# Loads issued earlier, values in blocks of two pairs, and bias rows moved to another batch, in a four-layer kernel

**Trace summary.** The page is one execution under the profiler, slowest core; times in us unless marked ns, Lnnn a source line. Parts: engine busy times, 40 slices in busy tenths (PEclk is TensorE's granted clock), DMA queues, the critical chain, the costliest instruction groups (busy, mean ns, idle before and its releaser), DMA issues. The chain is left out here.

```text
span 1415.3 us, 34451 instructions
## 1 busy us (share of the span) xinstructions
PE 1237.3 (87%) x12128; PEld 913.4 (65%) x12129; DVE 962.4 (68%) x2152; ACT 781.6 (55%) x2004; POOL 237.7 (17%) x249
## 2 busy tenths in 40 slices
PE   2979688946698999995699999999999999987998
PEld 1746455625477888884467777777777777754566
DVE  5744374457986656665677777777777777774988
ACT  2466336643585545542355555555555555653987
POOL 0234314441560222222000000000000000000000
PEclk9989988975999999998699999999999999996999
DMA  7411111110687868875300000000000000000000
GB/s 221 134 31 46 61 55 41 47 59 18 208 252 275 255 210 258 250 246 151 110 2 12 13 13 11 11 11 11 11 11 11 11 11 0 1 1 1 1 27 27
DMA packets 56664, 110.45 MB, mean 78 GB/s; under 512 B 5920, under 2 KB 32573, under 8 KB 56208
## 3 DMA queue, kind: packets, MB, share of 16 engines
q1 hardware_dynamic: 49984, 100.78, 21.7%
q0 software_dynamic: 6576, 8.29, 3.5%
HBM read 48.86 MB, written 16.58 MB: 46 GB/s over the span
## 5 line engine op out<-in xcount | busy, mean ns | idle before, releaser
L2112 ACT ACTIVATE m_xn<-psum 125x336 f32<-125x336 f32 x256 | 116.3, 454 | 113.9 <-PE psum L2028 113.9
L2104 ACT ACTIVATE m_w_lo<-psum,a_max 112x375 f32<-112x375 f32 x256 | 148.5, 580 | 6.9 <-DVE a_max L2167 6.9
L2028 PEld LDWEIGHTS psum<-ident,m_w_lo 112*125 112x125 f32 x768 | 114.9, 190 | 40.2 <-DVE m_w_lo L2177 15.0
L2028 PE MATMUL psum<-ident,m_w_lo 112*125 112x112 f32 x768 | 131.6, 280 | 8.6 <-DVE m_w_lo L2177 6.0
L1640 ACT ACTIVATE m_xn<-psum,m_b 128x128 f32<-128x128 f32 x280 | 80.0, 369 | 94.9 <-PE psum L1569 92.7
L2097 ACT ACTIVATE m_w_hi<-psum 128x375 f16<-128x375 f32 x128 | 62.7, 490 | 111.0 <-PE psum L2000 111.0
L2167 DVE TENSOR_REDUCE a_max<-psum 112x2 f32<-112x750 f32 x128 | 118.8, 929 | 4.9 <-PE psum L2017 4.6
L2177 DVE TENSOR_SCALAR m_w_lo<-m_w_lo,a_recips 112x375 f32<-112x375 f32 x256 | 113.0, 442 | 5.0
L2042 PE MATMUL psum<-m_xn,m_w_lo 125*64 125x112 f32 x1536 | 103.4, 270 | 6.4 <-DVE a_oT_lo L2212 4.6
L2042 PEld LDWEIGHTS psum<-m_xn,m_w_lo 125*64 125x64 f32 x1536 | 76.2, 138 | 43.3 <-issue 18.3
L851 ACT ACTIVATE a0h_p<-psum 125x896 f32<-125x896 f32 x96 | 86.1, 923 | 27.8 <-PE psum L941 27.3
(11 more groups left out here) (305 smaller groups left out, 3243.5 us busy)
## 6 DMA issues: line engine op xcount, KB each, us to landing
m_raw<-m_w_hi SPq DMA_DIRECT2D x18, 512.0 KB
m_raw<-m_w_lo SPq DMA_DIRECT2D x18, 512.0 KB
xT_hi<-m_w_hi SPq DMA_DIRECT2D x17, 512.0 KB
xT_lo<-m_w_lo SPq DMA_DIRECT2D x17, 512.0 KB
a0h_vb<-a_v SPq DMA_DIRECT2D x16, 421.9 KB
m_w_hi<-m_w_in SPq DMA_DIRECT2D x26, 256.0 KB, 3.8
m_w_lo<-m_w_in SPq DMA_DIRECT2D x26, 256.0 KB, 3.6
a0kv_ctx<-ctx_in SPq DMA_DIRECT2D x16, 375.0 KB, 7.7
```

Source lines behind the costliest of these rows:

```text
L2028: last = nc.tensor.transpose(ps_pt[:, t * NQ:(t + 1) * NQ], p[:, t * KW:(t + 1) * KW], g.ident[0:NQ, 0:NQ])
L2104: nc.scalar.activation(pf[h % P_BUFS][:, :], psum[0:NQ, h % 4, 0:NK], ACT.Exp, bias=neg_max[h // 2 % 4][:, h % 2:h % 2 + 1], accum_out=sum ...
L2112: nc.scalar.activation(pT[h % T_BUFS][:, :], ps_pt, ACT.Copy).then_inc(s["p_out"], 1)
```

**Old kernel.**

| | us |
|---|---|
| median of 3 runs (lowest, highest) | 1418.95 (1412.75, 1420.17) |
| profiled execution: its time, its span | 1417.06, 1415.3 |
| busy in the span: TensorE, VectorE, ScalarE, GpSimd | 1237.3, 962.4, 781.6, 237.7 |
| second attention, 36 us of its middle (896 to 932): TensorE busy, VectorE busy, ScalarE busy | 35.66, 26.41, 20.42 |
| last batch, 1262 to 1272: TensorE busy, VectorE busy | 7.86, 7.30 |
| mean granted TensorE clock of the profiled execution, of full speed | 0.942 |

**Task.**

```python
x = x + cross_attention_0(layernorm(x), ctx)   # Q, K l2-normalised; softmax; Wo; own layernorm
x = x + mixture(layernorm(x))                  # 8 experts, top 2, and a dense one: 256 -> 1024 -> 256
x = x + cross_attention_1(layernorm(x), ctx)   # w_q, w_kv, softmax(q k / 8) v, w_out, b_out
x = x + ffn_1(layernorm(x))                    # 256 -> 1024, rounded piecewise-linear gelu, -> 256

def cross_attention_1(query, context):
    q, (k, v) = query @ w_q, split(context @ w_kv)
    attn = softmax(einsum('bhqd,bhkd->bhqk', q, k) * 64 ** -0.5)
    return einsum('bhqk,bhkd->bhqd', attn, v) @ w_out + b_out
```

**Patch.** x is loaded in four parts of four batches, its statistics are taken as each part lands, and the first attention's weight loads are issued in that first block behind x. The experts' first loads move from the layernorm to the block of the first keys and values. Four contexts of the second half get buffers of their own and are loaded in the block of the first heads, ahead of that block's value loads. In the second attention the values of two pairs are computed together at every fourth step. The bias rows go from batch 15 (after odd steps 1 to 13) to batch 1 (steps 1, 5, 7, 9 and 13); the diff's loop counts them 0 to 4.

```diff
--- before.py
+++ after.py
@@ -47,6 +47,7 @@
 ROWS = HB * HD0
 UNITS = KT * G0
 HALF = BATCH // 2
+EARLY_RAWS = 4
 
 E, FF = 8, 1024
 NE = E + 1
@@ -132,7 +133,6 @@
         g.stats = sbuf(g, stack, "stats", [NQ, BATCH, 6])
         g.col = {n: sbuf(g, stack, "col_" + n, [NQ, BATCH]) for n in
                  ("sum", "dif", "m2", "mean", "d2", "veps", "var", "sd", "rstd")}
-        start(g)
         m = mixture_buffers(g, stack)
         attention0(g, "ln0", m)
         f = ffn1_buffers(g, stack)
@@ -168,15 +168,28 @@
     return sbuf(g, where, name + "_hi", shape, F16), sbuf(g, where, name + "_lo", shape, F16)
 
 
-def start(g):
+def start(g, s_w):
 
     nc = g.nc
-    s_x, s_ident = g.sem("x_loaded"), g.sem("ident_set")
+    s_ident, s_stats = g.sem("ident_set"), g.sem("x_measured")
+    s_x = g.x_loaded
     with g.block() as block:
         @block.sync
         def _(sp):
-            sp.dma_start(g.xs[:, :, :], g.x).then_inc(s_x, 16)
-            sp.wait_ge(s_x, 16)
+            for c in range(CHUNKS):
+                some = slice(c * CB, (c + 1) * CB)
+                sp.dma_start(g.xs[:, some, :], g.x[:, some, :]).then_inc(s_x[c], 16)
+            for dst, src in s_w.loads:
+                sp.dma_start(dst, src).then_inc(s_w.sem, 16)
+            for c in range(CHUNKS):
+                sp.wait_ge(s_x[c], 16)
+
+        @block.vector
+        def _(dve):
+            for b in range(BATCH):
+                dve.wait_ge(s_x[b // CB], 16)
+                nc.vector.bn_stats(g.stats[:, b, :], g.xs[:, b, :]).then_inc(s_stats, 1)
+            dve.wait_ge(s_stats, BATCH)
 
         @block.gpsimd
         def _(pool):
@@ -355,17 +368,21 @@
 
 
 
-def context_buffers(g, where, name, raws=2, again=None):
+def context_buffers(g, where, name, raws=2, again=None, early=()):
 
 
     c = Named()
     c.raws = raws
-    c.raw = [sbuf(g, where, f"{name}_ctx{u}", [P, 2, NK]) for u in range(raws)]
+    c.raw = [*early, *(sbuf(g, where, f"{name}_ctx{u}", [P, 2, NK]) for u in range(len(early), raws))]
     c.hi = [sbuf(g, where, f"{name}_ctx_hi{u}", [P, NK], F16) for u in range(2)]
     c.lo = [sbuf(g, where, f"{name}_ctx_lo{u}", [P, NK], F16) for u in range(2)]
     c.st = [sbuf(g, where, f"{name}_ctx_st{u}", [P, NK], F16) for u in range(2)]
-    c.loaded = again.loaded if again else [g.sem(f"{name}_ctx_loaded{u}") for u in range(raws)]
-    c.loads_done = 32 if again else 16
+    if raws > 2:
+
+        c.loaded = again.loaded if again else g.x_loaded + [g.sem(f"{name}_ctx_loaded{u}") for u in range(CHUNKS, raws)]
+        c.loads_done = [16 * ((b < CHUNKS) + (2 if again else 1)) for b in range(raws)]
+    else:
+        c.loaded = [g.sem(f"{name}_ctx_loaded{u}") for u in range(raws)]
     c.hi_done, c.lo_done, c.passed = (g.sem(f"{name}_ctx_{n}") for n in ("hi", "lo", "passed"))
     return c
 
@@ -383,7 +400,7 @@
         wait_apart(pool, c.loaded[u], (b - u) * 8 + 16, c.passed)
     else:
         raw = c.raw[b]
-        pool.wait_ge(c.loaded[b], c.loads_done)
+        pool.wait_ge(c.loaded[b], c.loads_done[b])
     for part, hi in enumerate((c.hi[u], c.st[u])):
         g.nc.gpsimd.tensor_copy(hi[:, :], raw[:, part, :]).then_inc(c.hi_done, 1)
 
@@ -422,6 +439,7 @@
         first = ExitStack()
         with first, ExitStack() as tmp:
 
+            g.x_loaded = [g.sem(f"x_loaded{c}") for c in range(CHUNKS)]
             c0, junk0 = keys_values_buffers(g, first, 0)
             raw_q, raw_o = (sbuf(g, tmp, "a0_raw_" + n, [P, DK, D]) for n in "qo")
             raw_0, raw_1 = (sbuf(g, tmp, f"a0_raw_kv{n}", [P, 2 * D]) for n in range(2))
@@ -435,14 +453,16 @@
                                (m.gamma, "ln_gamma", NQ), (a.beta, "ln_beta", NQ)):
                 loads.append((t[0:rows, :], w["L0_xattn_" + n].partition_broadcast(rows)))
             s_w = weight_loads(g, "a0_w", loads)
-            layernorm(g, ln, s_w, *c0.loads, *m.ahead)
+            start(g, s_w)
+            layernorm(g, ln, *c0.loads, measured=True)
             split_weights(g, "a0_w", s_w,
                          [(raw_q[:, :, :], [t[:, :, :] for t in a.wq]), (raw_o[:, :, :], [t[:, :, :] for t in a.wo]),
                           (raw_0[:, :], [t[:, :] for t in a.wkv0]), (raw_1[:, :], [t[:, :] for t in a.wkv1])])
-            attention0_keys_values(g, a, 0, c0, junk0)
-        attention0_heads(g, a, 0)
+            attention0_keys_values(g, a, 0, c0, junk0, m.ahead)
         with ExitStack() as tmp:
-            attention0_keys_values(g, a, 1, *keys_values_buffers(g, tmp, 1, c0))
+            early = [sbuf(g, tmp, f"a0kv1_early{u}", [P, 2, NK]) for u in range(EARLY_RAWS)]
+            attention0_heads(g, a, 0, [(c0.loaded[u], early[u], HALF + u) for u in range(EARLY_RAWS)])
+            attention0_keys_values(g, a, 1, *keys_values_buffers(g, tmp, 1, c0, early))
         attention0_heads(g, a, 1)
 
 
@@ -571,9 +591,9 @@
     return q
 
 
-def keys_values_buffers(g, where, half, again=None):
-
-    c = context_buffers(g, where, f"a0kv{half}", HALF, again)
+def keys_values_buffers(g, where, half, again=None, early=()):
+
+    c = context_buffers(g, where, f"a0kv{half}", HALF, again, early)
     c.loads = []
     for b in range(HALF):
         load = Named()
@@ -582,7 +602,7 @@
     return c, sbuf(g, where, f"a0kv{half}_junk", [P, D])
 
 
-def attention0_keys_values(g, a, half, c, junk):
+def attention0_keys_values(g, a, half, c, junk, ahead=()):
 
 
     nc, psum = g.nc, g.psum
@@ -604,9 +624,12 @@
         @block.sync
         def _(sp):
             if half:
-                for load in c.loads:
+                for load in c.loads[EARLY_RAWS:]:
                     for dst, src in load.loads:
                         sp.dma_start(dst, src).then_inc(load.sem, 16)
+            for load in ahead:
+                for dst, src in load.loads:
+                    sp.dma_start(dst, src).then_inc(load.sem, 16)
 
         @block.gpsimd
         def _(pool):
@@ -695,7 +718,7 @@
                 nc.scalar.activation(a.nq[:, :], a.ssq[:, :], ACT.Sqrt).then_inc(s_norm, 1)
 
 
-def attention0_heads(g, a, half):
+def attention0_heads(g, a, half, ahead=()):
 
 
 
@@ -750,6 +773,8 @@
                     wait(sp, s["pv"], b - 1)
                     sp.dma_start(vb[u][:, :, :], a.v[:, bass.ds(b * KT, KT), :]).then_inc(s["v"][u], 16)
 
+                for sem, dst, b in ahead:
+                    sp.dma_start(dst[:, :, :], g.ctx[b]).then_inc(sem, 16)
                 paired_loop(sp, body, HALF)
 
             @block.vector
@@ -2068,10 +2093,12 @@
                         if h % 2 == 0 and (more or h + 4 < H1):
                             scores(*following(b, u, h + 4))
 
-                        if h % 2 == 0 and h >= 4:
-                            values(b, u, (h - 4) // 2)
-                        elif h % 2 == 0 and not (isinstance(b, int) and b == 0):
-                            values(b - 1, 1 - u, HPAIRS - 2 + h // 2)
+                        if h % 4 == 2 and h > 2:
+                            for j in range((h - 6) // 2, (h - 6) // 2 + 2):
+                                values(b, u, j)
+                        elif h == 2 and not (isinstance(b, int) and b == 0):
+                            for j in range(HPAIRS - 2, HPAIRS):
+                                values(b - 1, 1 - u, j)
                         if h == Y_AT and not (isinstance(b, int) and b == 0):
                             project(b - 1, 1 - u)
                         if more:
@@ -2251,8 +2278,8 @@
                                 residual(b - 1, 1 - u)
                         if isinstance(b, int) and b == BATCH - 2 and h % 2 == 1:
                             ffn_lo(h // 2)
-                        if not more and h % 2 == 1:
-                            bias_rows(h // 2)
+                        if isinstance(b, int) and b == 1 and h in (1, 5, 7, 9, 13):
+                            bias_rows((1, 5, 7, 9, 13).index(h))
                     if not more:
                         o_lo(b, 1)
                         residual(b, u)
```

**After the run.** Run time went down by 0.9%.

The changed kernel takes 1405.97 us (median of 6 runs, 1404.2 to 1408.46) against 1418.68 before (1412.51 to 1420.88): 12.7 us less, a ratio of 0.991 with a 95% interval of 0.989 to 0.993. The forecast was 1403, in a range of 1395 to 1412. The profiled executions have spans of 1402.1 and 1415.3 us.

| reached at, us | before | after | lead |
|---|---|---|---|
| split of the first weights begins | 32.2 | 25.2 | 7.0 |
| first product of the second keys and values | 178.0 | 167.8 | 10.2 |
| router, first product | 330.2 | 320.1 | 10.1 |
| second attention, first transpose | 715.2 | 708.4 | 6.8 |
| second attention, last residual | 1287.4 | 1275.6 | 11.8 |

The account below looks back on a forecast made before the run. It took no engine as full where the change acts, except TensorE in the second attention (35.66 of 36 us). Terms -6.2 - 4.7 - 4 - 3 + 1.5 + 0.5 = -15.9 us, from 1418.95 to about 1403, range 1395 to 1412.

Parts of the forecast that it names:

- The start: Before the split of the first weights: split at about 26 instead of 32.20, a gain of 6.2 us.
- Both steps: At the start: only the contexts' 7.65 us of issues stay in the block; statistics overlap x's landing but for 1.3 us.
- The second keys and values: Four contexts already there: the 3.75 us wait goes, and perhaps a microsecond of the slow stretch, a gain of 4.7 us.
- The microsecond I had added for a shorter slow stretch: Second keys and values: of some 5.5 us at the lower clock after TensorE's wait, perhaps a microsecond goes.
- The second attention's steady batches: Second attention: first values of every four pairs come a step later; most of 4.6 us waiting for o_lo goes, 4 us.
- the strongest way to a slower kernel: Second attention: double value blocks and bare steps open a 1.6 us wait in each of 16 batches, giving about 1429 us.
- The last batch: Bias rows delay normalised heads on VectorE; four TensorE waits sum to 3.6 us, of which 3 are taken back.
- The bias rows in batch 1: Second attention, batch 1: 6.5 us of VectorE work meet about 9.6 us of slack and cost about 1.5 us.
- The value loads behind four contexts: Value loads of the first heads stand behind four contexts, a cost of 0.5 us.

**Why the prediction was right, and where it was not.**

The direction was right and the time lies in the range (12.7 us gained, 15.9 forecast), in part because errors cancel: the steady loop and the start gave more than was counted, and a cost of about 4 us in the last two batches was left out. The main cause is the start, the largest single part: with it alone the kernel takes 1413.1 us instead of 1418.7, ratio 0.995 (0.993 to 0.998), and in the traces the first work on the weights begins at 25.2 us instead of 32.2. The other parts are read from traces and not from times of their own. Term by term:

- **The start, forecast 6.2 us, measured 7.0.** Both steps held. The block before the weights' split had ended when SyncE was through with its issues, and the statistics could overlap the loading of x. 31 issues in a row took SyncE 20.7 us (11.0 to 31.7), ended 2.8 us after the layernorm's last VectorE work and held the block open. With the weights' issues moved ahead of it the split follows that work, which ends at 24.8 instead of 28.95 us: 4.2 us earlier, where I had counted 3.3. I had left out that the last part of x is there 1.0 us sooner than the whole was. With x put back in one transfer the split came at 30.1 us, so loading x in parts is worth 4.9 us; the other 2.1 are the 2.8 of the issues, less 0.8 that the layernorm loses as its function table now loads inside its chain and a change of block stands there. Moving the experts' first loads out of the block was not needed: with them back in it the split came at 25.3. The Trainium skill, DMA: Bandwidth & Descriptors, under Issuing engines are not separate DMA queues, calls the sequencer's issue time usually small beside the transfer; that holds here for one context (0.96 us to issue, 7.7 us from issue to landing by the profile's page of the kernel before), but not for what 31 of them add up to.
- **The second keys and values, forecast 4.7, measured 3.4.** GpSimd's wait ahead of the first context went from 3.75 us, for its transfer, to 0.42 us, for none, and TensorE's from 8.40 to 5.05. With the start changed alone and no context loaded early TensorE stood 8.41 us, so the early contexts are the cause. The Trainium skill, DMA: Bandwidth & Descriptors, in Rules for kernel authors, says to issue a transfer early and to wait for it late, and these rows agree. The microsecond I had added for a shorter slow stretch did not come in the changed kernel's trace: after 5.05 us of idle time the products ran at the lower clock for 5.6 us, as long as after 8.40. In the six other traces it was 2.6 to 6.0 us and didn't go by the length of the wait (3.4 after 8.41, 2.6 and 6.0 after 5.04), so a single trace doesn't price it.
- **The second attention's steady batches, forecast 4 us, measured 5.9 from the residual of batch 0 to that of 13 (0.51 in a steady batch), by another reason than mine.** I had counted only the waits for the low halves of the outputs. Those went, but they are 0.37 us of a batch, and new waits for the normalised heads behind the steps left without values took 0.50 back, far less than the 1.6 us a batch that I had named as the strongest way to a slower kernel. What is left is TensorE's own time: two value blocks back to back take 1.30 us, apart 2 x 0.73. With two doublings in a batch instead of four, which frees the same waits, a batch took 35.56 us, between 35.77 and 35.26.
- **The last batch, forecast 3 us gained by the bias rows' going, measured 2.5 to 2.8, but the stretch became 1.6 us longer.** This is the step that failed, twice over. I had priced the doubled values only where TensorE is full, and in the last two batches they cost about 4 us. And the 3 us stood on a misread row: TensorE's wait of 1.27 us was put down to a bias instruction of 1.47 us that started 0.13 us before the wait's end, when the head it waited for was all but done. It stands behind the residual and a batch's statistics, and is 1.27 us still with the bias rows gone. The sum of TensorE's waits fell by only 1.0 us with single values (9.2 to 8.2), and most of the rest of the 2.5 is a smaller loss to the clock (5.1 to 3.4), which I had not counted; that the sum comes near 3 is in part luck. (The bias work is eight instructions, after odd steps 1 to 9 of batch 15, not seven over steps 1 to 13 as said with the change.) Five kinds of kernel, from the residual of batch 13 to that of 15 (idle: the sum of TensorE's waits; lost: duration times one minus the granted clock, summed over windows of 2 us):

| values, bias rows | stretch, us | idle | lost to the clock |
|---|---|---|---|
| single, batch 15 (before; start alone) | 56.8; 56.8 | 9.2; 9.2 | 5.1; 5.1 |
| single, batch 1 | 54.3 | 8.2 | 3.4 |
| doubled, batch 15 | 61.2 | 10.9 | 8.5 |
| doubled, batch 1 (changed; x whole; experts' loads back) | 58.4; 57.2; 59.7 | 8.9; 9.3; 9.3 | 8.6; 5.1; 8.5 |
| two blocks of four doubled, batch 1 | 56.4 | 8.4 | 5.1 |

The bias rows cost 2.5 us there with single values and 2.8 with doubled ones. The doubled values cost 4.1 us (58.4, the mean of three, against 54.3) and 4.4 (61.2 against 56.8). These are one trace against one to three, and the three with the same second attention lie 2.5 us apart, so the sign is clear and the size is not. Of the 4.1, 0.9 is idle time, and the time lost to the clock grew by 4.0 (8.6, 5.1 and 8.5 against 3.4). Those two overlap, as TensorE also waits while its clock is low. Counting only the time in which it was at work at the lower level, 6.2 us with single values and 13.8, 10.0 and 15.6 with doubled ones, and half of that as lost, the clock accounts for about 3.5 of the 4.1. The granted clock stood at 1.00 up to the residual of batch 14 in all three kernels with single values and at 0.91 to 0.95 in all five with doubled blocks. The last batch has no pieces to put between the heads, so that a step without values is one in which TensorE waits. The windows of the changed kernel there:

```profile
1241.00:1245.00 4.00, 2.42 (x19) 1.51 (x15) 2.19 (x5) 2.53 (x8) 0.00 (x0) 1.00 0.00 0
1245.00:1249.00 4.00, 3.44 (x25) 2.60 (x27) 1.73 (x4) 1.82 (x6) 0.00 (x0) 0.57 0.02 4
...
1253.00:1257.00 4.00, 2.07 (x13) 1.44 (x14) 2.90 (x8) 2.77 (x9) 0.65 (x1) 0.84 0.00 0
1257.00:1261.00 4.00, 4.00 (x33) 3.01 (x32) 1.43 (x3) 1.01 (x3) 0.00 (x0) 0.50 0.00 0
```

The clock (the column before the last two) falls after, or in, a window in which TensorE was busy for 2.1 or 2.4 of 4 us, and the work behind runs at the lower level, 1.2 GHz for 0.50. The Trainium skill, TensorE: Matmul & The Clock Gate, in What's actually happening, has the array's clock at 1.2 or 2.4 GHz, by how busy the engine has lately been; the rows agree, and a value like 0.57 is then a window holding both. That the clock carries most of the cost rests on these columns and on the traces of one and the same second attention: with 10.0 us of work at the lower level the stretch took 57.2 us, with 15.6 it took 59.7. No run held the clock at full speed while leaving the values doubled.

- **The bias rows in batch 1, forecast 1.5 us, measured 0.3** with doubled values (35.86 against 35.54 us, from the residual of batch 0 to that of batch 1) and nothing with single ones (36.10 in both). Four of the eight instructions lie ahead of the residual of batch 0, and the way to it from the first transpose took 49.3 us with and without them. VectorE's slack took them.
- **The value loads behind four contexts, forecast 0.5 us:** the first product of the second keys and values, behind the first heads, came 10.2 us earlier, with 7.0 and 3.4 gained up to there. The 0.2 us between were lost ahead of the first heads' own work, which took 83.0 us in both kernels: the loads cost nothing there.

The parts add up to 7.0 + 3.4 + 5.1 in the second attention, 15.5 us, while the profiled spans differ by 13.2 and the medians by 12.7. That 15.5 is so near the 15.9 of the forecast is luck: the second attention's 5.1 stands for 5.5 forecast as 4 and 3 gained and 1.5 lost, none of which came so. The rest lies in two stages whose code the change does not touch. The experts' stage, from the end of the dense part to the second attention's first transpose, took 276.9 us before and 280.2 after; the changed kernel's trace shows a wait of 1.9 us for a transfer and a clock of 0.84 behind it. But of the six other traces, five have 276.4 to 277.5 us and one 280.1, with the start changed in all of them: this looks like a draw from run to run and not like a cost of the earlier loads, though its cause stays open. The last layer, from its first product to its last residual, took 108.7 us before and 107.3 after, with mean granted clocks of 0.93 and 0.94. It took 108.8 at 0.93 with the start changed alone, and 110.4 to 110.6 at 0.90 in the five other kernels, all of which have the bias rows or the values of the second attention changed. So the changed kernel's own trace, its fastest run, may flatter it there, and whether the change costs the last layer some 1.6 us is not shown.

**What to carry to other kernels.**

Look at when the issuing engine of a block ends, not only at its arithmetic: with the weights' issues moved into the block that waits for x, and x measured in four parts, the start gained 7.0 us. Two short blocks of TensorE work of one kind side by side saved 0.16 us each time, but in a stretch where TensorE waits anyway, an evenly spread order was worth about 4 us, most of it by the granted clock. A long instruction near a wait need not be its cause: look at whether it started before the awaited work was done. Where a change helps the steady loop and its last turns differ in kind, price the last turns on their own rows.

**What the runs showed of the hardware.**

- Issuing a context's transfer took SyncE 0.96 us apiece with the weights issued just ahead in the same block (7.65 for eight), 0.56 in the changed kernel (4.48) and 0.53 to 0.65 in the six other kernels, which all issue the weights a block earlier.
- x came down in four parts no slower than in one: the last part was there at 10.3 us, the whole at 11.3, with the same loads behind.
- The time lost to the clock in the last two batches was 3.4, 5.1 or 8.5 to 8.6 us over the eight traces, and two kernels with the same second attention lost 5.1 and 8.6 us (stretches of 57.2 and 58.4), so that a microsecond or two there is not read from one trace. A third kernel with that second attention lost 8.5 us and took 59.7.
